# Expert tiles in seven tabled parts, with the attention of later batches between them

**Profiler page.** How to read it: one execution, slowest core, us unless ns; L and a number is a source line. 1 busy time by engine, 2 the same in 40 slices (tenths; PEclk the granted TensorE clock), 3 DMA queues, 4 the chain that set the end, 5 groups by cost and what they waited for, 6 DMA issues and landing times.

```text
span 995.8 us, 23310 instructions
## 1 busy us (share of the span) xinstructions
PE 812.0 (82%) x6527; PEld 682.5 (69%) x6533; DVE 520.2 (52%) x1308; ACT 401.4 (40%) x647; POOL 347.3 (35%) x462
## 2 busy tenths in 40 slices
PE   1777730767638999999999999999999999956566
PEld 1564320764327888888888888888888888844443
DVE  4775664775634544444444444444444444437777
ACT  3673351443411443444343444343444343434444
POOL 1000577737763122222222222222222222234445
PEclk9757675555769999999999999999999999978999
DMA  9866236855675333323232323232322222449996
GB/s 325 305 216 233 76 133 204 288 171 178 214 227 165 58 70 90 89 64 85 68 90 69 90 63 85 68 90 70 89 63 63 69 69 70 136 138 358 382 371 213
DMA packets 198140, 147.02 MB, mean 148 GB/s; under 512 B 104328, under 2 KB 185248, under 8 KB 197984
## 3 DMA queue, kind: packets, MB, share of 16 engines
q1 hardware_dynamic: 176576, 98.57, 34.7%
q0 software_dynamic: 12960, 35.54, 10.0%
q10 hardware_dynamic: 8576, 12.58, 3.6%
HBM read 64.95 MB, written 63.07 MB: 129 GB/s over the span
## 4 chain that ended last, share of the span: by engine, by line
PE 61%; POOL 12%; issue 9%; DMA 8%; DVE 5%; SPq 3%; ACT 1%; ACTq 1%; POOLq 0%; DVEq 0%
PE PS L1454 38%; PE PS L1468 18%; POOL sorted_dram L648 10%; DMA xn_both_ways<-xt_dram 3%; PE PS L1373 2%; DMA xn_both_ways<-_attn_hidden_states_dram 2%; PE PS L1351 1%; DMA sorted_dram<-work,gcol 1%; PE PS L1363 1%; POOL xn_both_ways L687 1%; DMA xn_both_ways<-y_dram 1%; DVE xn_both_ways L1258 1%; SPq L563 1%; DVE work L996 1%; PE PS L1507 1%
## 5 line engine op out<-in xcount | busy, mean ns | idle before, releaser
L1454 PE MATMUL PS<-xn_both_ways,weights 128*128 128x256 f16 x3408 | 385.2, 273 | 2.3 <-DMA xn_both_ways<-sorted_dram 2.3
L1454 PEld LDWEIGHTS PS<-xn_both_ways,weights 128*128 x3408 | 334.2, 98 | 42.2 <-issue 2.8
L1211 DVE SCALAR_TENSOR_TENSOR xn_both_ways<-PS,sc,xn_both_ways 128x512 f32<-128x512 f32 x142 | 106.6, 750 | 241.8 <-ACT xn_both_ways L836 240.3
L836 ACT ACTIVATE xn_both_ways<-PS,sc 128x512 f32<-128x512 f32 x142 | 97.6, 687 | 289.2 <-PE PS L1454 289.2
L1468 PE MATMUL PS<-weights,xn_both_ways 128*128 x1704 | 197.6, 273 | 0.4 <-DVE xn_both_ways L1216 0.4
L1468 PEld LDWEIGHTS PS<-weights,xn_both_ways 128*128 128x128 f16 x1704 | 166.6, 98 | 20.0 <-issue 0.7
L668 POOL DMA_INDIRECT y_dram<-xn_both_ways,gcol x142 | 136.4, 961 | 84.8 <-POOL gcol L664 60.2
L648 POOL DMA_INDIRECT sorted_dram<-work,gcol x128 | 132.2, 1033 | 49.3 <-issue 35.7
L664 POOL CAST gcol<-idxf 128x2 uint32<-128x2 f32 x71 | 13.2, 185 | 337.9 <-ACT xn_both_ways L846 329.9
L1216 DVE TENSOR_TENSOR xn_both_ways<-xn_both_ways 128x512 f16<-128x512 f32 x142 | 97.4, 686 | 6.2
L840 ACT CAST xn_both_ways<-xn_both_ways 128x512 f16<-128x512 f32 x142 | 87.1, 613 | 22.1 <-DVE xn_both_ways L1211 22.1
(11 more groups left out here) (216 smaller groups left out, 653.6 us busy)
## 6 DMA issues: line engine op xcount, KB each, us to landing
xn_both_ways<-y_dram SPq DMA_DIRECT2D x64, 256.0 KB, 4.8
weights<-in_L_ffn_w_dram ACTq DMA_DIRECT2D x24, 512.0 KB, 6.7
xn_both_ways<-_attn_hidden_states_dram SPq DMA_DIRECT2D x16, 512.0 KB, 6.4
xs_dram<-work SPq DMA_DIRECT2D x16, 512.0 KB, 3.8
work<-xs_dram SPq DMA_DIRECT2D x16, 512.0 KB, 4.3
xt_dram<-xn_both_ways SPq DMA_DIRECT2D x8, 1024.0 KB, 8.1
out_dram<-xn_both_ways SPq DMA_DIRECT2D x32, 256.0 KB, 5.4
xn_both_ways<-_attn_hidden_states_dram SPq DMA_DIRECT2D x28, 256.0 KB, 4.8
```

Source lines behind the costliest of these rows:

```text
L836: a.activation(SG[:, 2 * h:2 * h + 2, :], PS[:, 2 * h:2 * h + 2, 0:TS], ACT.Silu, scale=sc[:, 2:3]).then_inc(s_sg, 1)
L1211: v.scalar_tensor_tensor(SG[:, 2 * h:2 * h + 2, :], PS[:, 2 * h:2 * h + 2, TS:2 * TS], sc[:, 6:7], SG[:, 2 * h:2 * h + 2, :], ALU.mult, AL ...
L1454: last = t_.matmul(psGU[f][:, m, :], WR[:, ds(w + at, P)], XG[q][:, xl, kc, :], start=n == 0, stop=n == 3 * KC - 1)
```

**Timings so far.**

| what | value |
|---|---|
| time, median of 3 runs | 999.71 us (998.97 to 1003.1) |
| profiled execution, its own time | 997.69 us |
| its span | 995.8 us |
| TensorE matmul busy (PE) | 812.0 us, 82% |
| TensorE weight load (PEld) | 682.5 us, 69% |
| VectorE (DVE) | 520.2 us, 52% |
| ScalarE (ACT) | 401.4 us, 40% |
| GpSimd (POOL) | 347.3 us, 35% |
| chain that ended last: TensorE | 61% of the span |

**Computes.**

```python
xn = _layernorm(x, axis=-1)
# attention
mixed_q = xn @ Wq + bq
mixed_k = xn @ Wk + bk
q_w = softmax((mixed_q @ Wqa + bqa) * scale, axis=1)        # over the 1,024 tokens of a batch
pooled_q = einsum('bsh,bshd->bhd', q_w, mixed_q by heads)
mixed_qk = mixed_k * pooled_q
k_w = softmax((mixed_qk @ Wka + bka) * scale, axis=1)
pooled_k = einsum('bsh,bshd->bhd', k_w, mixed_qk by heads)
s = (pooled_k * mixed_q) @ Wt + bt + mixed_q
# experts: 8 experts, 256 -> 512 -> 256
top_vals, top_idx = top_k(xn @ router_w, 2)
combine = softmax(top_vals) at top_idx, 0 elsewhere
f = sum over e of combine[e] * ((silu(xn @ w1[e]) * (xn @ w3[e])) @ w2[e])
out = x + s * silu(f)
```

**Modification.** Norm, routing and slots are done for the first two batches alone, and for each later batch between expert tiles. The tile tables come in seven parts: the first covers the tiles that two routed batches fill, each later one is computed when one more batch is routed, and only whole tiles of rows are listed until the last part. The attention now goes by pairs of batches (four pairs), at fixed places in a period of 16 tiles; its output is made from transposes kept in SBUF, between tiles, and stored to DRAM as `s`. Transposes of `xn` for the router and the attention are made by DMA from the fp16 halves. The router uses a weight split in three bf16 parts. The token rows are scattered straight from SBUF. The tail of 32 stages loads `x`, `s` and the two expert results into a ring of six, and has no matmuls. Loops are unrolled. The core of the diff:

```diff
+    NS = 2 * T // TS + E - 1
+    BTILES = 2 * S // TS
+
+    def ready(batches):
+        return NS if batches == B else BTILES * batches - (E - 1)
+
+
+    PARTS = [(0, 2)] + [(b, 1) for b in range(2, B)]
+    SEGMENTS = [(0 if p == 0 else ready(b), ready(b + k)) for p, (b, k) in enumerate(PARTS)]
...
+    BESIDE = {}
+    NST = NT // 2
+    TRING = 6
...
-            def step(i, h, results=True, inputs=True):
-
-                p = i * TQ + h
-                sp.wait_ge(s_o, p * 2 + (2 + TQ))
-                sp.dma_start(rows(out_t, p, 2), OB[h]).then_inc(s_ost[h], 16)
-                if results:
-                    load_results(i + 1, h)
-                if inputs:
-                    load_inputs(i + 1, h)
-                if not (isinstance(i, int) and i == 0 and h == 0):
-                    sp.wait_ge(s_ost[h - 1], (i if h else i - 1) * 16 + 16)
-                    sp.sem_inc(s_ofree, 2)
...
+            def load_inputs(k):
...
+                else:
+                    sp.wait_ge(s_ost[k % TRING], (k // TRING) * 16)
...
+                sp.dma_start(xr, x_t[:, 2 * k:2 * k + 2, :]).then_inc(s_tx[k % TRING], 16)
+                sp.dma_start(sr, s_t[:, 2 * k:2 * k + 2, :]).then_inc(s_tx[k % TRING], 16)
...
+            def load_results(k):
+                yg, xr, sr = STG[k % TRING]
+                sp.wait_ge(s_yst, y_count(k) * SUB * 16)
+                for c in range(2):
+                    n = c * NT + 2 * k
+                    sp.dma_start(yg[:, c], y_t[:, n:n + 2, :]).then_inc(s_ty[k % TRING], 16)
+
+            def store_out(k):
+                yg, xr, sr = STG[k % TRING]
+                sp.wait_ge(s_o, k + 1)
+                sp.dma_start(out_t[:, 2 * k:2 * k + 2, :], sr).then_inc(s_ost[k % TRING], 16)
+
...
+            def load_quarters(n, j):
...
+                if m >= 2:
+                    sp.wait_ge(s_pxc, m - 1)
+                else:
+                    sp.wait_ge(s_zero, 16)
+                sp.dma_start(PX[m % 2], xn_q[a, :, :, j, :]).then_inc(s_pxl[m % 2], 16)
...
+                if u in (3, 9):
+                    for j in range(2, QT):
+                        load_quarters(2 * a + u // 6, j)
...
+            for k in range(NBESIDE, min(NBESIDE + TRING, NST)):
+                load_inputs(k)
+            for k in range(NBESIDE, min(NBESIDE + TRING, NST)):
+                load_results(k)
+            for k in range(NBESIDE, NST):
+                store_out(k)
+                if k + TRING < NST:
+                    load_inputs(k + TRING)
+                    load_results(k + TRING)
...
+            def slots(p, half):
...
+            def tables(p):
+
...
+                t0, t1 = SEGMENTS[p]
+                last = p == len(PARTS) - 1
+                whole_tiles(bounds[:, 2, :], TS - 1 if last else 0)
+                classes = [2]
+                if p == len(PARTS) - 2:
+                    classes = [0, 2]
+                if last:
+                    classes = [0, 1, 2]
+                lo_, len_, st, en_, w_ = (TB[:, m, :] for m in range(5))
...
+                step = 272 // J if J > 16 else 16
+                for at in range(t0, t1, step):
+                    N = min(step, t1 - at)
+                    a3, b3, m3 = (view(RT, m * 288, [N, J]) for m in range(3))
+
+                    def each_j(ap):
+                        return ap.rearrange("p (t j) -> p t j", t=1).broadcast_to([P, N, J])
+
+                    slot_of = iotaS[:, at - t0:at - t0 + N]
+                    its = slot_of.rearrange("p (t j) -> p t j", j=1).broadcast_to([P, N, J])
+                    v.tensor_tensor(a3, its, each_j(st[:, 0:J]), ALU.is_ge)
+                    v.tensor_tensor(b3, its, each_j(en_[:, 0:J]), ALU.is_ge)
+                    ch(v.scalar_tensor_tensor(m3, its, float(TS), each_j(w_[:, 0:J]), ALU.mult, ALU.add))
+                    ch(v.tensor_tensor(a3, a3, b3, ALU.subtract))
+                    ch(v.tensor_tensor(m3, m3, a3, ALU.mult))
+                    ch(v.reduce_sum(b3[:, :, 0], m3, X))
+                    ch(v.tensor_scalar(rowoff[:, at:at + N], b3[:, :, 0], float(TRASH), None, ALU.add))
+                    for n in range(len(classes)):
+                        last_ = v.tensor_tensor(
+                            m3[:, :, n * E:(n + 1) * E], a3[:, :, n * E:(n + 1) * E],
+                            iotaE[:, :].rearrange("p (t j) -> p t j", t=1).broadcast_to([P, N, E]), ALU.mult)
+                    ch(last_)
+                    ch(v.reduce_sum(expf[:, at:at + N], m3, X))
+                    ch(v.tensor_scalar(woff[:, at:at + N], expf[:, at:at + N], float(3 * 2 * CH), None, ALU.mult))
...
+            statistics(0, 0)
+            norm(0, 0)
+            router_weights()
+            statistics(0, 1)
+            halves_lo(0, 0)
+            norm(0, 1)
+            statistics(1, 0)
+            halves_lo(0, 1)
+            norm(1, 0)
+            statistics(1, 1)
+            halves_lo(1, 0)
+            norm(1, 1)
+            v.tensor_copy(WA, wqa4).then_inc(s_wa, 1)
+            halves_lo(1, 1)
+            choose(0, 0)
+            choose(0, 1)
+            slots(0, 0)
+            slots(0, 1)
+            scales()
+            for c in range(NCH // 2):
+                lo(c)
+            tables(0)
+            fold_bias(0)
+            for c in range(NCH // 2, NCH):
+                lo(c)
+            for t in range(FIRST_SLOT, 0):
+                for a, j in conv_at(t):
+                    convert(a, j)
...
+                if (b := batch_at(t, 2)) is not None:
+                    choose(b - 1, 0)
+                if (b := batch_at(t, 3)) is not None:
+                    slots(b - 1, 0)
+                    slots(b - 1, 1)
+                if (b := batch_at(t, 4)) is not None:
+                    tables(b - 1)
+                for k in stages_at(t - 1):
+                    gated(k)
+                hidden(t, 0)
+                for ca, cj in conv_at(t):
+                    convert(ca, cj)
+                if (b := batch_at(t, 2)) is not None:
+                    choose(b - 1, 1)
+                hidden(t, 1)
...
+            def scores(n):
+                a, k = divmod(n, 2)
+                Af = AK if k else AQ
+                pe.wait_ge(s_Ac, a + 2 if k else 1)
+                pe.wait_ge(s_cv, (a + 1) * PT_)
+                if not k and a:
+                    pe.wait_ge(s_as, a * PT_)
+                for kc in range(KC):
+                    for c in range(QB):
+                        last = t_.matmul(psS[HP * c:HP * (c + 1), :], Af[:, kc, HP * c:HP * (c + 1)],
+                                         XT[:, c * QT:(c + 1) * QT, kc, :], start=kc == 0, stop=kc == KC - 1)
                 last.then_inc(s_sc, 1)
...
+            def weighted_sums(n, j):
+                m = n * QT + j
                 pe.wait_ge(s_ptc, n + 1)
-                for j in range(TPB):
-                    for b in range(GB):
-                        last = t_.matmul(psX[HP * b:HP * (b + 1), 0:D], PT[:, j, HP * b:HP * (b + 1)],
-                                         XN[:, b * TPB + j, :], start=j == 0, stop=j == TPB - 1)
-                last.then_inc(s_px, 1)
-                after_sums()
+                pe.wait_ge(s_sum, n + 1)
+                pe.wait_ge(s_pxl[m % 2], (m // 2 + 1) * 16)
...
+            def attention_out(i):
+                a, j = divmod(i, PT_)
+                pe.wait_ge(s_we, 2 * a + 2)
+                if j >= 4 and j % 2 == 0:
+                    pe.wait_ge(s_as, i - 2)
+                for kc in range(KC):
+                    last = t_.matmul(psAtt[i % 4], XT[:, j, kc, :], WE[j // TPB][:, kc, :], start=kc == 0,
+                                     stop=kc == KC - 1)
+                last.then_inc(s_at, 1)
...
-            gate_up(0, 0, 0)
-            with pe.Fori(0, (NS - 3) // 2) as i:
-                for q in range(2):
-                    t = i * 2 + 1 + q
-                    gate_up(t, 1 - q, i + q)
-                    down(t - 1, q)
-            t = NS - 2
-            gate_up(t, 1, (NS - 3) // 2)
-            down(t - 1, 0)
-            gate_up(t + 1, 0, (NS - 1) // 2)
-            down(t, 1)
-            down(t + 1, 0)
...
+            held = None
+            for t in range(NS):
+                for p, (first, _) in enumerate(SEGMENTS):
+                    if t == first and p:
+                        pe.wait_ge(s_tables, p + 1)
+                w = gate_up(t)
+                a, u = pair_at(t)
+                if u == 1:
+                    swap_max(2 * a)
+                if u == 7:
+                    swap_max(2 * a + 1)
+                if u == 2:
+                    probs_transposes(2 * a)
+                if u == 8:
+                    probs_transposes(2 * a + 1)
+                if u in (3, 9):
+                    for j in range(2):
+                        weighted_sums(2 * a + u // 6, j)
+                if u == 4:
+                    px_transposes(2 * a)
+                if u == 10:
```

(186 more changed lines are left out.)

1806 lines of the change are left out of this document (883 added, 923 removed).

**Forecast.** The prediction took three stages in a row: a front before the first tile, tiles on a full TensorE with added work and stalls, and a store-bound tail. 135 + 750 + 150 = 1,035 us, taken as 1,025, range 960 to 1,075.

**Outcome.** The kernel now needs 22.8% more time.

The kernel takes 1,229.11 us (1,225.29 to 1,231.73) against 1,000.25 us: a ratio of 1.228, 95% interval 1.224 to 1.232. It is slower by 229 us. The forecast was 1,025 us, slower, with a range from 960 to 1,075.

A forecast was written before the change was run, and what follows sets the result against it.

The forecast's parts named there:

- the three stages: Time before first expert tile, tiles with TensorE busy throughout, and tail; forecast to shrink, grow and grow.
- its sum of 1,035 us: Whole kernel: front 135, tiles 750 and tail 150 us added, before the forecast took 1,025 us.
- Front: Before the first tile: 317.5 us falls to about 135, from 50 us of loading plus VectorE's chained steps.
- The splitting of the weights: In the front: VectorE still makes 48 low halves of expert weights, 34 us, after norms, routing and scales.
- Work on TensorE between tiles: In the tile stage: attention output, scores, weighted sums, folds, transposes and routing add 145 us at full clock.
- Stalls: In the tile stage: TensorE's waits add an estimated 45 us, bringing 560 to 750 us with the added work.
- two reasons: For the 45 us: VectorE's table and slot chains ahead of a hidden product, or a second pair of quarters still loading.
- What the attention output costs there: Between tiles: 192 instructions took 52.9 us before, so all 256 were priced at about 70 us.
- Tail: Last stage: SyncE waits for each store just issued before loading six ahead; 150 us against 118.
- 26 steps: In the tail: 26 waits for a store's landing of 5.4 us each make 140 us.
- the ends of the tail: In the tail, outside the 26 steps: about 10 us more.
- The way to the other side: Tail waits overlap loads, about 115 us, and tiles hardly stall, 715 us: 965 us in all; faster by over 0.5% 0.33.

**Why the prediction was wrong.**

The kernel became 229 us slower (233 us by the two profiled executions). By the profiles, the stage ahead of the first tile gave back 153 us, the tiles took 299 us more, and the tail 87 us more.

**The main cause is SyncE's single in-order queue of DMA issues: what the tail and the tiles need stands in it behind waits and issues of other transfers.** In the tail the order of the waits alone did it. With nothing changed but that the tail waits for the store before and not for the one just issued, the kernel took 1,146.23 us instead of 1,229.11, 82.9 less. In the tiles it was the DMA transposes of the later batches, for attention and router: with them left out and nothing moved, the kernel took 1,143.77 us, 85.3 less. Together these are 168 of the 229 us, if they add up; the two edits together, without a third, were not run.

The rest, some 61 us, lies in the tiles: with the transposes out, TensorE was busy there 161 us longer than before and still idle for 54 us, 215 us in all, against the 153 us that the earlier start gave back. With both edits made, and nearly all of the attention output's products left out as well, the kernel took 1,024.5 us, still above the 1,000.25 of before.

Point by point:

- **Direction.** Slower was forecast, with a chance of 0.59, and the three stages moved the ways forecast. The size fell short by 204 us of the figure given, 194 of its sum of 1,035 us: 29 in the front, 109 in the tiles, 55 in the tail. The forecast had taken 10 us off its sum because its estimates for the front and the stalls leaned to the safe side; both were too small.
- **Front: forecast 135 us, measured 164.5.** The splitting of the weights was given 34 us for its low halves; by the chain it runs from 106.9 to 150.5 us with the first tables inside. The last 14 us, up to 164.5, are the last transposes of the first pair and the load of the first tile's rows. Much of the rest lies ahead of the splitting. One of four rounds in the chain (start, us, what; L742 and L915 make the high and the low halves of a block of tokens, L414 issues the router's transposes, L725 squares weights for their scales):

```profile
42.77 1.05 ACT halves L742
43.94 1.24 DVE halves L915
45.19 1.31 SPq L414
46.55 1.28 SPq L414
47.87 1.26 SPq L414
49.18 2.48 DMA half_transposes<-halves
...
53.19 2.47 ACT xn_transposed L725 x3
...
56.03 1.05 ACT halves L742
```

  Halves, router transposes and three squares of weights follow one another, 13.3 us a round, and the transposes' issues and landing are about half of it. This was read from the trace only; no run tried it, and which term of the forecast's 135 us was too small stays open.
- **Work on TensorE between tiles: 145 us forecast, about 155 us measured.** TensorE's busy time in the tile stage rose from 560.1 to 739.65 us, by 179.6; about 24 us of it is the expert products at a slower clock (their two groups took 409.3 and 197.7 us, together 607.0, where they took 385.2 and 197.6, together 582.8, before). This step missed by 10 us.
- **Stalls: 45 us forecast, 120 us of idle time measured, and 24 us more in the expert products at a slower clock.** This is the step that failed most. The mean granted clock was 1.00 (2.4 GHz) over the tiles before and is 0.93 now, and 0.77 to 0.81 in tiles with idle time, which means that part of each ran at the lower level of 1.2 GHz. The forecast gave two reasons. VectorE's chains for tables and slots do hold TensorE, but for little: the folds of the output weights wait 11.2 us for VectorE, 7.5 of them in one place where it first makes a table. The quarters of the normed tokens that are still loading cost 20.2 us. The larger reason was not named. TensorE waits 39.6 us for the router's DMA transposes, 26.3 us in front of the scores, whose transposes VectorE has to join first, and 14.3 us for the hidden product, 80 us in all; with the transposes out these three fall to 11.6 us. All in all, leaving the transposes out took 66 us of idle time and 18 us of busy time away. In the tiles where the next pair's transposes are made, VectorE stands between the two halves of the hidden product until SyncE's transposes land, and SyncE stands at a store until VectorE has normed a block. The loads of the tiles' rows come late by this too, but TensorE waited only 1.2 us for them. When the 48 DMA transposes for the attention of the later batches stayed, but VectorE did not wait for them nor SyncE for VectorE's joining, the kernel took 1,194.92 us; with them left out it took 1,172.24. So about 34 us of their 57 was the mutual wait. Of the other 23 us about 16 show as TensorE's wait for the router's transposes, which stand behind them in the queue (36.1 us with them, 19.8 without). For the router's own transposes, worth 28 us more, waits, issues and traffic were not told apart.
- **What the attention output costs there.** It was priced at 70 us, by its busy time, and took 60.6. Leaving it out of the kernel as it is, but for small products of 9.3 us, gave only 18.2 us, since several of its tiles were held for longer than the work takes; with the transposes out as well it gave 41.9 us of the tile stage, where TensorE's busy time fell by 47.3. Its busy time was near its price only where nothing else held the tiles.
- **Tail: 150 us forecast, 205.3 measured.** The mechanism was right: the loads wait for the store just issued. The size was off. The step was taken as the store's landing, 5.4 us; it is the landing, some 5 us, and after it four load issues of 0.37 to 0.47 us with their gaps, 7.0 us in the mean of 24 steps. 26 steps of the missing 1.6 us are 42 of the 55 us; the other 13 are the ends of the tail, which were given 10 us.
- **The way to the other side**, a faster kernel, was that these loads overlap, so that the tail stays near 115 us, and that the added work makes hardly a stall. As written they do not; one exchange in SyncE's order makes them overlap, and then the tail takes 124.6 us.

The Trainium skill (DMA: Bandwidth & Descriptors, the section on the anatomy of one DMA) says that a DMA's semaphore wait is held by the sequencer that issues it, before dispatch. The trace agrees: in the tail SyncE stood at the landing of each store, some 5 us, and the next store, which went out 0.04 us after the four load issues and so was ready, stood behind this wait, while the DMA engines were busy 0.59 of the time.

**What to carry to other kernels.**

When work is moved between the tiles of a full engine, follow the in-order queue that feeds them issue by issue: sum the issue times per tile, and look for a wait on an engine which itself waits for something later in the same queue. A wait for the newest transfer cost its landing and the issues behind it here, 7.0 us a step; waiting for the one before took the tail from 205.3 to 124.6 us. The Trainium skill (DMA: Bandwidth & Descriptors, on two transposing streams in flight at once) warns that transposes issued from two engines must not be in flight together, so a second queue for them needs care; no run here tried that.

**What the runs showed of the hardware.**

- A DMA transpose of 128 rows of 512 fp16 values held SyncE's queue for 1.22 us (median of 64, at the least 1.19) and landed about 2.5 us after, where a plain 256 KB load took 0.37 to 0.47 us of the queue (medians) and landed in 4.6 to 4.9 us where it read expert results. The Trainium skill (DMA: Bandwidth & Descriptors, Issuing engines are not separate DMA queues) says that the time to initiate a DMA is usually small beside the DMA itself; the plain loads agree (a tenth), but for the transposes it is half of the landing, and the measurement decides.
- Stores of 256 KB landed in 4.7 to 5.2 us (medians for the four kinds of buffer) with DMA busy 0.59 of the tail, and in 5.1 to 5.4 us with 0.88, when the tail waited for the store before.
- With the attention output's matmuls left out, tile 16, in which TensorE idles, had a mean granted clock of 0.66 where it was 0.77, and lasted 25.3 us where it was 22.6: less work in a stalled tile bought nothing there. Why it lasted longer was not tried.
